# Pairwise interactions of 26 features: products right behind a tile's transposes, dense rows copied tile by tile, loads five tiles ahead

## The diff under test

The products of a tile now follow its own transposes, and TensorE's loop has one tile per turn; emb_t and gram_ps have one buffer each. VectorE and ScalarE handle the Gram matrix of tile t before the chunks of tile t+1, and ScalarE takes five of the eight chunks. The dense copy is 128 rows behind each store, instead of 1024 rows behind each eighth. The load issued behind the store of tile t is that of tile t+5, for which the store of tile t-3 must have ended. The number of slots stays 8.

```diff
--- before.py
+++ after.py
...
 QUAD = 32
 NQUAD = P // QUAD
 SLOTS = 8
-AHEAD = 6
+AHEAD = 5
 BANK = 512
 CHUNKS = 8
 
...
 
     HALVES = 2
     PER_BANK = QUAD // HALVES
+    ACT_CHUNKS = (0, 1, 3, 5, 7)
+    DVE_CHUNKS = (2, 4, 6)
     assert max(n for _, n in chunks) * P <= BANK and PER_BANK * NL <= BANK
 
     sparse_t = sparse.rearrange("(t p) n -> t p n", p=P)
     out_t = out.rearrange("(t p) n -> t p n", p=P)
-    dense_g = dense.rearrange("(g b) n -> g b n", g=groups)
-    out_g = out.rearrange("(g b) n -> g b n", g=groups)
+    dense_t = dense.rearrange("(t p) n -> t p n", p=P)
 
     with ExitStack() as ctx:
         def sb(name, shape):
...
 
         row_buf = sb("row_buf", [P, SLOTS, row_w])
 
-        emb_t = [sb(f"emb_t{i}", [P, QUAD, NQUAD, QUAD]) for i in range(2)]
+        emb_t = sb("emb_t", [P, QUAD, NQUAD, QUAD])
         gram = [sb(f"gram{i}", [P, NL, QUAD]) for i in range(2)]
         gram_rows = [sb(f"gram_rows{i}", [P, NL, QUAD]) for i in range(2)]
         ident = sb("ident", [P, P])
         turned_ps = [ps(f"turned_ps{i}", 1) for i in range(TBANKS)]
-        gram_ps = [ps(f"gram_ps{i}", HALVES) for i in range(2)]
+        gram_ps = ps("gram_ps", HALVES)
 
         loaded = [sem(f"loaded{k}") for k in range(SLOTS)]
         stored = [sem(f"stored{k}") for k in range(SLOTS)]
...
         ident_ready = sem("ident_ready")
         turned = sem("turned")
         gathered = [sem(f"gathered{i}") for i in range(TBANKS)]
-        gram_done = [sem(f"gram_done{i}") for i in range(2)]
-        gram_moved = [sem(f"gram_moved{i}") for i in range(2)]
+        gram_done = sem("gram_done")
+        gram_moved = sem("gram_moved")
         gram_read = [sem(f"gram_read{i}") for i in range(2)]
 
         block = ctx.enter_context(nc.Block())
 
         START = 1
 
+        FREE = HALVES
         def earlier(g, u):
 
             return g * (SLOTS // 2) + u // 2
 
-        def chunk_views(u, c):
+        def chunk_views(c):
             f0, nf = chunks[c]
-            dst = emb_t[u % 2][:, :, :, f0:f0 + nf].rearrange("d q i f -> d i q f")
+            dst = emb_t[:, :, :, f0:f0 + nf].rearrange("d q i f -> d i q f")
             src = turned_ps[c % TBANKS][:, 0, :].rearrange(
                 "d (a i q) -> d i q a", a=BANK // P, i=NQUAD)[:, :, :, 0:nf]
             return dst, src
...
                     sp.wait_ge(stored[u], 16 * g)
                 sp.dma_start(row_buf[:, u, 0:sparse_w], sparse_t[g * SLOTS + u]).then_inc(loaded[u], 16)
 
+            def store(g, u):
+                sp.wait_ge(packed[u % 2], START + earlier(g, u) + 1)
+                sp.dma_start(out_t[g * SLOTS + u][:, 0:row_w], row_buf[:, u, :]).then_inc(stored[u], 16)
+                sp.dma_start(out_t[g * SLOTS + u][:, row_w:], dense_t[g * SLOTS + u]).then_inc(dense_copied, 16)
             def group(g, first=False, last=False):
                 for u in range(SLOTS):
-                    sp.wait_ge(packed[u % 2], START + earlier(g, u) + 1)
-                    sp.dma_start(out_t[g * SLOTS + u][:, 0:row_w], row_buf[:, u, :]).then_inc(stored[u], 16)
+                    store(g, u)
                     if not (first and u + AHEAD < SLOTS or last and u + AHEAD >= SLOTS):
                         load(g, u + AHEAD)
-                sp.dma_start(out_g[g][:, row_w:], dense_g[g]).then_inc(dense_copied, 16)
 
             for u in range(SLOTS):
                 load(0, u, first=True)
...
             group(groups - 1, last=True)
             for u in range(SLOTS):
                 sp.wait_ge(stored[u], 16 * groups)
-            sp.wait_ge(dense_copied, 16 * groups)
+            sp.wait_ge(dense_copied, 16 * tiles)
 
         @block.tensor
         def _(pe):
-            def turn(g, u, tile):
+            def turn(g, u):
+                tile = g * SLOTS + u
                 pe.wait_ge(loaded[u], 16 * (g + 1))
                 for c in range(CHUNKS):
                     f0, nf = chunks[c]
...
                         last = nc.tensor.transpose(at, row_buf[:, u, f * D:(f + 1) * D], ident[:, :])
                     last.then_inc(turned, 1)
 
-            def products(b, tile, pair):
-                emb = emb_t[b]
+            def products(tile):
+                for k in range(TBANKS):
+                    pe.wait_ge(gathered[k], START + (tile + 1) * USES)
                 for h in range(HALVES):
-                    if h == 0:
-                        for k in range(TBANKS):
-                            pe.wait_ge(gathered[k], START + (tile + 1) * USES)
-                    pe.wait_ge(gram_moved[b], START + pair * HALVES + h)
+                    pe.wait_ge(gram_moved, FREE + tile * HALVES + h - 1)
                     for j in range(PER_BANK):
                         q = h * PER_BANK + j
                         for i in range(NQUAD):
-                            at = gram_ps[b][i * QUAD:(i + 1) * QUAD, h, j * NL:(j + 1) * NL]
-                            last = nc.tensor.matmul(at, emb[:, q, i, :], emb[:, q, i, 0:NL], start=True, stop=True)
-                    last.then_inc(gram_done[b], 1)
-            for i in range(2):
-                pe.sem_inc(gram_done[i], START)
+                            at = gram_ps[i * QUAD:(i + 1) * QUAD, h, j * NL:(j + 1) * NL]
+                            last = nc.tensor.matmul(at, emb_t[:, q, i, :], emb_t[:, q, i, 0:NL], start=True, stop=True)
+                    last.then_inc(gram_done, 1)
+            QUARTET = SLOTS // 2
             pe.wait_ge(ident_ready, 1)
-            turn(0, 0, 0)
+            turn(0, 0)
             with pe.Fori(0, groups) as g:
-                with pe.Fori(0, SLOTS // 2) as s:
-                    for b in range(2):
-                        for k in range(SLOTS // 2):
-                            u = 2 * k + b + 1
-                            with pe.If(s == k):
-                                if u < SLOTS:
-                                    turn(g, u, g * SLOTS + u)
-                                else:
-                                    with pe.If(g < groups - 1):
-                                        turn(g + 1, 0, g * SLOTS + u)
-                        products(b, g * SLOTS + s * 2 + b, g * (SLOTS // 2) + s)
+                with pe.Fori(0, 2) as b:
+                    with pe.Fori(0, QUARTET) as s:
+                        products(g * SLOTS + b * QUARTET + s)
+                        for hi in range(2):
+                            with pe.If(b == hi):
+                                for lo in range(QUARTET):
+                                    u = hi * QUARTET + lo + 1
+                                    with pe.If(s == lo):
+                                        if u < SLOTS:
+                                            turn(g, u)
+                                        else:
+                                            with pe.If(g < groups - 1):
+                                                turn(g + 1, 0)
 
         @block.vector
         def _(dve):
             def gather(g, u):
                 g, u = g + u // SLOTS, u % SLOTS
-                for c in range(0, CHUNKS, 2):
-                    if c == 0:
-                        dve.wait_ge(gram_done[u % 2], START + earlier(g, u) * HALVES)
+                for c in DVE_CHUNKS:
                     dve.wait_ge(turned, (g * SLOTS + u) * CHUNKS + (c + 1))
-                    dst, src = chunk_views(u, c)
+                    dst, src = chunk_views(c)
                     nc.vector.tensor_copy(dst, src).then_inc(gathered[c % TBANKS], 1)
 
             def turn_blocks(g, u):
-                dve.wait_ge(gram_moved[u % 2], START + 1 + (earlier(g, u) + 1) * HALVES)
+                dve.wait_ge(gram_moved, FREE + (g * SLOTS + u + 1) * HALVES)
                 dve.wait_ge(packed[u % 2], START + earlier(g, u))
                 nc.vector.transpose(gram_rows[u % 2][:, :, :], gram[u % 2][:, :, :]).then_inc(gram_read[u % 2], 1)
 
             def group(g, last):
                 for u in range(SLOTS):
+                    turn_blocks(g, u)
                     if not (last and u == SLOTS - 1):
                         gather(g, u + 1)
-                    turn_blocks(g, u)
 
             for i in range(2):
                 dve.sem_inc(gathered[2 * i], START)
                 dve.sem_inc(gram_read[i], START)
-                nc.vector.memset(emb_t[i][:, :, :, NF:], 0.0).then_inc(zeroed, 1)
-            dve.wait_ge(zeroed, 2)
+            nc.vector.memset(emb_t[:, :, :, NF:], 0.0).then_inc(zeroed, 1)
+            dve.wait_ge(zeroed, 1)
             gather(0, 0)
             with dve.Fori(0, groups - 1) as g:
                 group(g, False)
...
         def _(act):
             def gather(g, u):
                 g, u = g + u // SLOTS, u % SLOTS
-                for c in range(1, CHUNKS, 2):
-                    if c == 1:
-                        act.wait_ge(gram_done[u % 2], START + earlier(g, u) * HALVES)
+                for c in ACT_CHUNKS:
```

(14 more changed lines are left out.)

## The program it belongs to

```python
emb = sparse_features.reshape(16384, 26, 128)
gram = jnp.einsum('bfd,bgd->bfg', emb, emb)
interactions = gram[:, _IU, _JU]     # 325 pairs, f < g
return jnp.concatenate([sparse_features, interactions, dense_features], axis=1)
```

## Where the time went without the edit

| what | value |
|---|---|
| median of three runs | 1211.55 us (1209.68 to 1212.61) |
| profiled execution | 1213.29 us, span 1211.5 us |
| DMA queue q1 | 53504 packets, 465.91 MB, 95.6% of 16 engines' span |
| PE / DVE / ACT / POOL busy | 825.2 / 448.4 / 504.7 / 439.4 us |
| load and store, issue to landing | 21.7 us and 26.1 us |
| transposes L131, products L146 | 516.5 us and 314.0 us busy in 128 tiles |
| chunk copy, ScalarE L209 / VectorE L176 | 549 ns / 643 ns |
| move out of PSUM L218, two per tile | 869 ns |
| block transpose L181, one per tile | 1011 ns |
| packing L249 | 438.7 us busy in 128 tiles |

### Its profile

How to read it: one execution, slowest core, us unless ns; L and a number is a source line. 1 busy time by engine, 2 the same in 40 slices (tenths; PEclk the granted TensorE clock), 3 DMA queues, 4 the chain that set the end, 5 groups by cost and what they waited for, 6 DMA issues and landing times.

```text
span 1211.5 us, 81259 instructions
## 1 busy us (share of the span) xinstructions
PE 825.2 (68%) x36096; PEld 778.2 (64%) x36096; DVE 448.4 (37%) x642; ACT 504.7 (42%) x769; POOL 439.4 (36%) x3206
## 2 busy tenths in 40 slices
PE   4687676766776677766775767667667676776762
PEld 4677666666666666666675757567667666665662
DVE  2344333433433333333333333334343343433331
ACT  2355343433434444443444434434344343443431
POOL 0354333433433334334333333333333433433342
PEclk8899888888989888888888888988898898887986
DMA  9599999979999999999999999999899999999997
GB/s 391 227 396 405 424 414 367 419 296 423 415 358 419 351 420 387 399 416 349 418 386 393 417 361 418 357 403 418 306 423 366 411 424 367 418 354 418 414 365 271
DMA packets 53515, 466.05 MB, mean 385 GB/s; under 512 B 4352, under 2 KB 20736, under 8 KB 20736
## 3 DMA queue, kind: packets, MB, share of 16 engines
q1 hardware_dynamic: 53504, 465.91, 95.6%
HBM read 226.49 MB, written 247.79 MB: 391 GB/s over the span
## 4 chain that ended last, share of the span: by engine, by line
DMA 67%; SPq 21%; PE 6%; issue 3%; POOL 1%; ACT 0%; DVE 0%; POOLq 0%; DVEq 0%
DMA out_dram<-row_buf 65%; SPq L104 16%; SPq L99 5%; PE turned_ps L131 3%; DMA row_buf<-sparse_dram 2%; PE gram_ps L146 2%; SPq L107 1%; POOL row_buf L249 1%; ACT gram L218 0%; DVE gram_rows L181 0%; DVE emb_t L176 0%; SPq L112 0%; ACT emb_t L209 0%; SPq L103 0%; SPq L98 0%
## 5 line engine op out<-in xcount | busy, mean ns | idle before, releaser
L131 PE MATMUL turned_ps<-ident,row_buf 128*128 128x128 f32 x3328 | 516.5, 326 | 333.6 <-DMA row_buf<-sparse_dram 321.5
L249 POOL COPY row_buf<-gram_rows 128x25 f32<-128x25 f32 (+24 forms) x3200 | 438.7, 202 | 755.2 <-DVE gram_rows L181 755.2
L131 PEld LDWEIGHTS turned_ps<-ident,row_buf 128*128 128x128 f32 x3328 | 477.8, 172 | 352.3 <-issue 342.6
L209 ACT COPY emb_t<-turned_ps 128x384 f32<-128x384 f32 x512 | 281.0, 549 | 530.1 <-PE turned_ps L131 529.5
L176 DVE COPY emb_t<-turned_ps 128x512 f32<-128x512 f32 (+1 forms) x512 | 319.2, 643 | 313.7 <-PE turned_ps L131 312.0
L146 PEld LDWEIGHTS gram_ps<-emb_t 128*32 128x32 f32 x32768 | 300.4, 109 | 60.9 <-issue 49.7
L146 PE MATMUL gram_ps<-emb_t 128*32 128x25 f32 x32768 | 314.0, 193 | 32.6 <-issue 15.2
L181 DVE STREAM_TRANSPOSE gram_rows<-gram 128x800 f32<-128x800 f32 x128 | 129.4, 1011 | 430.1 <-ACT gram L218 430.1
L218 ACT COPY gram<-gram_ps 128x400 f32<-128x400 f32 x256 | 222.4, 869 | 148.1 <-PE gram_ps L146 144.2
L209 ACT ACT_TABLE_LOAD x1 | 1.3, 1283 | 9.6 <-PE turned_ps L131 9.6
L192 DVE MEMSET emb_t<- 128x768 f32 x2 | 1.4, 698 | 1.3 <-PEq L262 1.2
## 6 DMA issues: line engine op xcount, KB each, us to landing
out_dram<-row_buf SPq DMA_DIRECT2D x128, 1826.5 KB, 26.1
row_buf<-sparse_dram SPq DMA_DIRECT2D x128, 1664.0 KB, 21.7
out_dram<-dense_dram SPq DMA_DIRECT2D x16, 512.0 KB
```

Of the source, the lines that this page charges most:

```text
L131: last = nc.tensor.transpose(at, row_buf[:, u, f * D:(f + 1) * D], ident[:, :])
L209: nc.scalar.copy(dst, src).then_inc(gathered[c % TBANKS], 1)
L249: last = nc.gpsimd.tensor_copy(row_buf[:, u, at:at + NL - f], gram_rows[u % 2][:, f, f + 1:NF])
```

## Forecast, written ahead of the run

The prediction took the DMA queue, busy 95.6% of the span, as the bound. From 1211.5 us it subtracted 33 (gaps), 6 (start), 3 (end) and 10 (slow stretches) to reach 1160 us, range 1140 to 1195.

## Measured

Run time went down by 1.1%.

The changed kernel takes 1197.88 us (median of 4 runs, 1196.88 to 1201.32) against 1212.08 us for the kernel before on the same chip: a ratio of 0.989, 95% interval 0.987 to 0.991. It is faster by 1.1%, clear of the spread of its runs, but by 14 us where 51 were forecast, and 3 us above the range.

What follows compares the result with a forecast made beforehand.

Steps and rivals of the forecast that it cites:

- three stores instead of two stay outstanding: DMA queue: with 128-row pieces behind each store, a third outstanding store helps remove the gaps; no cost of its own entered.
- tight but leaves the queue filled: Loads five tiles ahead: 45 us for a load's 31 us and some 14 us of work, judged sufficient.
- The gap behind a dense copy of 1024 rows: DMA queue runs dry behind each group's dense copy: about 2.2 us lost in each of 15 groups, 33 us to gain.
- the slow stretch behind it: For 10 us behind each gap the queue moves about 360 GB/s instead of 415: 21 us, half taken as 10 gained.
- 6 us at the start: First products wait for the next tile's transposes, DMA share 0.01 for 5 us; the new order gives back some 6 us.
- 3 us at the end: End of the kernel: the new order should give back about 3 us.
- held TensorE for off the path: TensorE's new chain takes about 7 us a tile, under the queue's 9 us, so one emb_t buffer costs nothing at full clock.
- TensorE at half clock: Rival: TensorE's chain of 9.5 us a tile becomes the limit, kernel about 1235 us; chance of slower overall 0.09.

## Afterwards

### Why the prediction was right in direction and too far

**The main cause of the measured outcome.** The new order of the work (with its single buffers, its one-tile loop and its split of the chunks) and the small dense pieces, 128 rows behind each store, are together worth 40 to 44 us: with both, and as few stores unfinished as before, the kernel took 1168 to 1169 us against 1209 to 1211. The change then gives 30 us of it back, because with loads five tiles ahead SyncE waits for the store of tile t-3 instead of t-2 before it issues a load. A third store stays unfinished and the queue is overfilled: loads took 30.8 us to land instead of 21.7, issuing one took up to 4.6 us instead of 0.35, and the slowest of the sixteen DMA engines, which before ended its share of a store 7 us behind the middle one, ended 21 us behind (its lag). Putting back only the wait for the store of tile t-2, with the loads still five ahead, took the kernel from 1198 to 1169 us.

**Where the prediction failed.** Its step was that three stores instead of two stay outstanding, and that this keeps the queue filled and costs nothing. It counted the third store as a help against gaps and entered no term for it in the sum of 1160 us. That missing term is 29 to 30 us of the 38 us by which it missed; without the third store the kernel stood at 1168 and 1169 us, 8 to 9 us from the forecast and inside the range of 1140 to 1195. It gave a load 31 us, which is what was measured afterwards (30.8), though the page before has 21.7; it read this as "tight but leaves the queue filled", where it was the sign of the overfull queue.

**The gap behind a dense copy of 1024 rows.** The prediction read a DMA share of 0.06 to 0.15 as a queue run dry, for want of anything behind the dense rows, and priced the gap at 33 us, with 10 us more for the slow stretch behind it. The gap went, as it said. But 0.06 is one engine of sixteen still working: fifteen had nothing left, while the issuing of the next store took 15.1 us and the engine that was behind worked on, and the gap was also where they came nearer to even: in the kernel before, the lag rose within a group of eight tiles from 4 to 8 us up to 7 to 13 us and fell back behind the copy. With the small pieces alone in the old kernel the time fell by 3 us (1209 to 1206), and the lag rose from 7 to 15 us. Only in the new order are the small pieces worth 18 us (1186 to 1168, six ahead). The 33 and 10 us were sized too large, and what the small pieces bring hangs on the rest of the change.

**The new order.** The prediction gave it 6 us at the start and 3 us at the end, and otherwise held TensorE for off the path. The start gave 9 us (the store of tile 7 ended at 103.5 us instead of 112.5; with the small pieces alone it ended at 113.4, so this is the order's). At the end the change lost 1 us by its loads five tiles ahead; with six ahead the end was 4 us shorter than before. In the middle the order was worth more than it foresaw: with six ahead and the dense rows left in groups the kernel took 23 us less (1209 to 1186), and in the profiled executions 18 us of the gain lie between the stores of tiles 7 and 119, though SyncE waited mostly for stores and little for the packing, in the old order (670 and 119 us) as in the new (653 and 122). The prediction had no term for this, and that nearly made up for the terms that were too large: that the kernel without the third store came so near to the sum is luck.

**How an order on TensorE reaches the DMA queue** is only partly shown. The pace is set by the last DMA engine. With small pieces and six ahead, it took 4.2 to 4.3 us for a dense piece and a load in either order, but from there to the end of the next store 4.98 us in the mean in the old order, mostly 4.6 us for one tile and 5.0 to 5.7 for the next, and 4.74 us, nearly the same for every tile, in the new one. Most of this is its own eight packets of a store: where the changed kernel's profile has such a packet running alone, it took 546 to 612 ns in 27 of 28 cases (median 574), 4.6 us for eight, while the median of all the engines' is 546 ns. Giving the new order a loop on TensorE that has two tiles written out per turn, as before the change, cost 13 us, so the shape of TensorE's program is a part of it. The Trainium skill, page "Runtime: NRT & Kernel Launch", section "Instruction fetch mechanics", says that an engine's instructions come by DMA as well, and that a taken branch to a page that isn't at hand forces a fetch. The recorded instruction packets of 8 KB took 0.3 to 0.8 us, but behind the first 170 us the profiles hold at most one of them, so that such fetches slow this engine in the steady part is a guess and not seen. With a quarter of the product instructions (the products of three rows in four left out) that engine's stretch up to the end of a store hardly shortened (4.74 to 4.69 us), so their number is a small part of it at most. What the remaining 25 us of the new order are was not isolated; the single buffers and the split of the chunks were not tried by themselves.

**The rivals.** The strongest way to the other side, TensorE at half clock as the limit at 1235 us, did not come about: the mean granted clock rose from 0.87 to 0.91. A loop of load, work and store in five tiles' time looked like the cause of the 30 us, as SyncE waits for the packing at all 128 tiles. Two runs speak against it: five ahead in the old kernel, whose work from landing to store is longer, cost only 12 us (1209 to 1221), and the added wait for a store, which can only lengthen such a loop, brought 29 us.

**What stays open.** Why overfilling makes the slowest engine slower still, 9.24 us a tile against 8.98, is not shown. It was not short of work: in tiles 40 to 117 every load had been issued 25 to 30 us before that engine came to the dense piece ahead of it. The extra time lies mostly in dense piece and load, which take 4.2 us in most tiles but more than 4.6 in 23 of these 78, up to 5.8; without the third store one tile in 78 passed 4.6. It does not follow how long the issuing of a load takes. The changed kernel with the dense rows in copies of 1024 and the loads five ahead was not measured, so what the small pieces are worth in the full queue is open.

### What to carry to other kernels

In this kernel a wait for an old transfer before a new one was issued also limited how much stood in the queue, so changing how far ahead the loads are issued changed two things; keep the limit when the distance is shortened, and look at the time from issue to landing and at the time that issuing takes. A DMA share near 1/16 was here not an empty queue but one engine at work for which fifteen waited, and removing such a gap gained only what that engine could gain. When a change has several parts, a part that brings 3 us alone can bring 18 with another, so price the parts in the company in which they will run.

### What the hardware showed that was not expected

- One of the sixteen DMA engines ended its share of the stores 7 us (kernel before) to 21 us (after) behind the middle one in the median, though all have the same rows and bytes. In the changed kernel the lag grew from 4 us at 113 us of the span to 18 us at 420 and was 20 to 23 from 500 to 1175. While it grew, the slices stood at up to 424 GB/s; from 480 us on none passed 403.
- More in the queue made it slower: with one store fewer allowed to be unfinished the kernel took 29 us less.
- The same work with TensorE's loop written for two tiles instead of one took 13 us more, while SyncE waited 794 us for stores and 102 for the packing (773 and 106 with the one-tile loop).
- With a quarter of the product instructions, the products of three rows in four left out, the store of tile 7 ended 9 us earlier, at 96.0 us instead of 105.4 (six ahead).
